# Residual loads issued by ScalarE, and logarithm and tanh touched ahead of their waits

**Profiler page.** How to read it: one execution, slowest core, us unless ns; L and a number is a source line. 1 busy time by engine, 2 the same in 40 slices (tenths; PEclk the granted TensorE clock), 3 DMA queues, 4 the chain that set the end, 5 groups by cost and what they waited for, 6 DMA issues and landing times. The chain is left out here.

```text
span 1373.0 us, 22815 instructions; the slowest of 8 cores (1340.2 to 1373.0 us)
## 1 busy us (share of the span) xinstructions
PE 1098.8 (80%) x5999; PEld 509.3 (37%) x5999; DVE 728.4 (53%) x1725; ACT 603.8 (44%) x1455; POOL 309.4 (23%) x330
## 2 busy tenths in 40 slices
PE   4599899796766658888779999968999997776762
PEld 2334344342422223333334444434555553332321
DVE  5026677674888583836424666223333332285777
ACT  2336668475663645664441111334555553121112
POOL 3101111121022323224212020212222221382310
PEclk9899999898977869898989999989999999898896
DMA  9979999997679857986989999596666669799994
GB/s 142 163 110 148 135 140 173 128 139 110 104 167 117 183 133 165 189 149 126 172 177 148 171 200 189 145 335 211 233 236 232 234 230 310 275 323 326 317 321 192
DMA packets 148087, 264.27 MB, mean 192 GB/s; under 512 B 23728, under 2 KB 77744, under 8 KB 147968
## 3 DMA queue, kind: packets, MB, share of 16 engines
q0 software_dynamic: 68256, 137.07, 56.5%
q1 hardware_dynamic: 79712, 125.74, 30.2%
HBM read 267.45 MB, written 91.75 MB: 262 GB/s over the span
## 5 line engine op out<-in xcount | busy, mean ns | idle before, releaser
L1732 PE MATMUL ps<-sdw,hsr 128*128 128x512 bf16 x512 | 128.0, 415 | 40.8 <-DVE y1r L2006 39.7
L1660 PE MATMUL ps<-wxs,xT 128*128 x632 | 153.8, 387 | 6.3 <-DMA wxs<-wb_sp 5.2
L955 ACT ACTIVATE p_b<-ps_sc,mn_sb 128x128 bf16<-128x128 f32 x256 | 91.8, 363 | 118.9 <-DVE mn_sb L1186 117.5
L1505 POOL DMA_INDIRECT xr<-y1b_sp,tok x79 | 74.8, 946 | 261.9 <-PE tr L1669 200.9
L1984 DVE TENSOR_TENSOR h<-sg,ps 128x256 bf16<-128x256 bf16 x79 | 33.3, 421 | 167.2 <-ACT sg L1756 167.2
L2011 DVE SCALAR_TENSOR_TENSOR y1r<-cg,wk,y1r 128x1024 f32<-128x1024 f32 x64 | 82.2, 1285 | 41.1 <-DMA cg<-ys_sp,slotu 37.0
L1660 PE MATMUL ps<-wxs,hT 128*128 x316 | 85.0, 393 | 22.2 <-DVE yb L1998 19.5
L343 POOL DMA_DIRECT2D ring<-x_oth x56 | 39.4, 707 | 253.8 <-PE ps_pool L487 241.2
L1732 PEld LDWEIGHTS ps<-sdw,hsr 128*128 128x128 bf16 x512 | 52.8, 105 | 116.4 <-issue 68.0
L1183 DVE COPY_PREDICATED ps_sc<-pick,ps_sc 128x256 f32<-128x256 uint32 x128 | 54.5, 426 | 75.3 <-PE ps_sc L576 74.9
L367 POOL TENSOR_TENSOR xres<-xres,outbrep 128x1024 f32<-128x1024 f32 x16 | 37.6, 2350 | 215.9 <-DMA xres<-x_own 215.9
(11 more groups left out here) (231 smaller groups left out, 2011.3 us busy)
## 6 DMA issues: line engine op xcount, KB each, us to landing
ys_sp<-yb SPq DMA_DIRECT2D x79, 512.0 KB, 3.1
ring<-x_oth POOLq DMA_DIRECT2D x56, 512.0 KB, 12.4
wb_sp<-wx_in POOLq DMA_DIRECT2D x16, 768.0 KB, 20.7
wxs<-wx_in POOLq DMA_DIRECT2D x12, 768.0 KB, 41.9
xres<-x_own SPq DMA_DIRECT2D x16, 512.0 KB, 11.7
y_sp<-y1f SPq DMA_DIRECT2D x16, 512.0 KB, 9.7
hsr<-hs_sp SPq DMA_DIRECT2D x16, 512.0 KB, 14.5
y1r<-y_sp SPq DMA_DIRECT2D x16, 512.0 KB, 11.9
```

The lines of the kernel that those rows point to most:

```text
L955: a = e.activation(out=p_b[:, G % 2, hh * 128:(hh + 1) * 128], in_=ps_sc[G % 2][:, hh * 256 + 128:hh * 256 + 256], func=AF.Exp, bias=mn_sb ...
L1505: e.indirect_dma_start(out=xr[i % 3][:], out_offset=None, in_=d["y1b_sp"], in_offset=bass.IndirectOffsetOnAxis(ap=tok[:, i:i + 1], axis=0) ...
L1660: m = e.matmul(out, x, wxs[at // 512][:, bass.DynSlice(off, 512)], start=start, stop=stop)
L1732: m = e.matmul(psd[T % 2][nh][:], hsr[:, T % 4, c, :], sdw[:, c, nh * 512:(nh + 1) * 512], start=(c == 0), stop=(c == 15))
```

**Old kernel.**

- time, median of 3: 1390.79 us (1379.23 to 1443.45)
- the profiled execution: 1374.55 us, its span 1373.0 us
- spans of the 8 cores: 1340.2 to 1373.0 us
- TensorE busy: 1098.8 us, 80% of the span
- VectorE busy: 728.4 us, 53%
- ScalarE busy: 603.8 us, 44%
- GpSimd busy: 309.4 us, 23%
- load of a residual tile: x16, 512 KB, median 11.7 us from issue to landing
- bias added to a residual tile on GpSimd: x16, 2350 ns each

**Reference program.**

```python
x = L0_attn_x                                   # [1, 16384, 1024]
x = _layernorm(x + _L0_attn_ref(x, ...))        # mixed @ out_w + out_b inside
x = _layernorm(x + _L0_ffn_ref(x, ...))         # silu(x@sg) * (x@su) @ sd + routed experts

def _layernorm(x, axis=-1, eps=1e-5):
    m = jnp.mean(x, axis=axis, keepdims=True)
    v = jnp.var(x, axis=axis, keepdims=True)
    return (x - m) / jnp.sqrt(v + eps)
```

**Change tried.** SyncE no longer waits for `y0` and no longer issues the loads of tiles 2 to 15; ScalarE issues the load of tile T + 2 at the end of `norm(T)`. At the head of `norm`, ahead of the wait for the statistics, ScalarE takes the logarithm of a constant column; at its end, for tiles 4 to 14, it takes the tanh of that column. Both results go into columns that are overwritten later.

```diff
@@ sync_a, for T in range(16)
             if T == 4:
                 store(3)
-            if T + 2 < 16:
-                e.wait_ge(y0, 2 * (T + 1))
-                load_x(T + 2)
             e.wait_ge(y1f_ok, T + 1)
             e.dma_start(out=d["y1_sp"][T], in_=y1f[:, T % 2, :]).then_inc(k.s_y1st[T % 2], 16)
@@ scalar_a
         def norm(T):
+            e.drain()
+            e.activation(out=lnv[:, T:T + 1], in_=t["epsv"][:], func=AF.Ln, bias=t["epsv"][:, 0:1])
+            e.drain()
             e.wait_ge(agg, T + 1)
             e.activation(out=lnv[:, T:T + 1], in_=mv[:, T, 1:2], func=AF.Ln, bias=t["epsv"][:, 0:1])
             e.drain()
...
             e.activation(out=y1f[:, T % 2, :], in_=y0b[:, T % 2, :], func=AF.Identity,
                          scale=rstd[:, T:T + 1], bias=nmr[:, T:T + 1]).then_inc(y1f_ok, 1)
+            if 4 <= T < 15:
+                e.activation(out=lnv[:, T + 1:T + 2], in_=t["epsv"][:], func=AF.Tanh)
+            if T + 2 < 16:
+                e.dma_start(out=xres[:, T % 2, :], in_=d["x_own"][(T + 2) * 128:(T + 3) * 128, :]
+                            ).then_inc(s_xres[T % 2], 16)
```

**Predicted.** It took a ring of TensorE, VectorE and ScalarE to bound the stage; -3 + 2 + 4 - 4 + 2 - 2 gave about -1 us, and 1383 us was set between 1374.55 and 1390.79 us, range 1368 to 1400.

**Outcome.** The edit cost 0.89% of the run time.

The changed kernel took 1387.1 us (median of 20 runs, 1375.48 to 1449.59), the kernel before 1378.92 us in the same comparison; the ratio is 1.0089 with a 95% interval of 1.0056 to 1.0122. Ratios here are of the fast runs alone, while the medians are of all runs and lie 8.2 us apart. By the ratio the change made the kernel slower by about 12 us, where about 1 us less was forecast.

A forecast was written before the change was run, and what follows sets the result against it.

The forecast's parts named there:

- +4 us early, -4 us late: Output projection to shared gate/up: tile 3's load leaves 6.5 us later, tile 13's 4 us earlier; both shifts reach TensorE.
- The early loss: Tile 3's residual load follows a normalization and leaves 6.5 us later, reaching TensorE as about +4 us.
- The late gain: Tile 13's residual load can go at 643.7 us instead of 647.84 us, reaching TensorE as about -4 us.
- The issue on ScalarE: Issuing residual loads, 0.78 and 1.91 us on SyncE's queue, now holds ScalarE, some 2 us in all on the path.
- faster landings: Residual loads on a queue without stores ahead of it should land sooner and give back about 2 us.
- hidden table loads: ScalarE's 1.28 us table loads leave the wait for a gate product: at most 9 us off, counted as -3 us.
- their own time: 27 touches of 0.29 us each are 8 us of ScalarE, of which some 2 us delay a normalization.

**Why the prediction was wrong.**

- **The main cause** is that two loads of residual rows now leave late and GpSimd's list hands the lateness on. ScalarE issues the load of tile T + 2 at the normalization of tile T, and it reaches the normalizations of tiles 5 and 9 some 20 us after VectorE has their statistics (21.4 and 18.7 us before the change), since evictions, gates and a tanh come first in its list. The load of tile 7, which SyncE issued 18.8 us before tile 5's normalization, now goes out with it; tile 11's went out 5.6 us before tile 9's. GpSimd works in order, and behind the bias of tiles 7 and 11 it has the differences from which VectorE mixes the next four tiles, whose results TensorE needs. With the loads alone moved, and no touches, the kernel took 1.0102 of the time before (1.0045 to 1.0159), and TensorE waited 20.4 us for the mixing instead of 12.0 (medians of the cores, 500 to 730 us). With the loads still as late but GpSimd's differences ahead of the bias of these two tiles, it took 1.0008 (0.9972 to 1.0045) and that wait was 8.9 us. The chain runs through GpSimd's list. At tile 7 this is clean: the stretch from tile 6 to 7 took 12.7 us before, 16.3 with the loads alone moved, 12.8 with the loads of tiles 7 and 11 put back on SyncE, and 12.8 with the differences first.

- **At tile 11** the late rows are only one part. Their bias began 10.3 us behind tile 9's normalization with the loads alone moved, 7.0 us before; with the touches it was 5.8 us in the changed kernel and 3.7 us with the touches alone. Another part is likely a collision: with the rows of tile 12 already there, GpSimd goes from the differences straight into the bias of tile 12 while VectorE mixes, and the slowest pair of mixing additions behind tile 9 took 4.35 us on all 8 cores of the changed kernel, where it took 2.77 us before. The kernel with the differences first takes away both the wait and the collision, so how the loss divides between them was not separated, nor how much that order would gain in the kernel before.

- **The step that failed** is the prediction's term for the moved loads, "+4 us early, -4 us late", which took them to cancel. It was drawn from the loads of tiles 3 and 13, by asking when each leaves and who waits for those rows; the wait that grew is not one for rows, and the tiles that mattered, 7 and 11, had no such wait before: tile 7's rows were there well ahead of its sum, so they looked free. Their cost came through what GpSimd does next. The loads moved the stretch from tile 4 to the shared expert by 210.3 - 201.7 = 8.6 us; the sum had nothing for it. That the time of 1387.1 us lies near the forecast 1383 us is luck: that figure was a point between two times of the kernel before, which then measured 1378.92 us, and the forecast difference was about -1 us where +12 us came.

- **The early loss** of 4 us did not show: from tile 0 to tile 4 the medians were 71.7 us before and 69.7 us after, inside the spread of the cores. Tile 3's load left later, as forecast, but its rows were ready sooner behind the issue: the bias began 5.1 us after it instead of 10.3 us.

- **The late gain**, forecast at 4 us, was real, larger than that, and given back. VectorE's waits for residual rows between 500 and 730 us fell from 22.4 to 6.5 us and tile 12 to 13 took 11.5 us instead of 20.3. But tile 12 to the shared expert took 68.0 us after 68.4. The stores of the hidden and the normalized tiles, for which nobody waited before, were now waited for 16.8 us (median of the cores' sums, 500 to 730 us), and 34.5 us where the differences were put ahead as well. Why these stores came to be waited for stays open. GpSimd, released sooner, issued its last weight casts closer together (the last four within 8.2 us, from 666.2 to 674.4 us, instead of 29.0 us, from 673.2 to 702.2 us, on core 1), but that does not go with the waits: the last four lay within 8.4 us at the median of the cores in the changed kernel and within 19.5 us with the differences first, where the waits were twice as long, and the core with the closest casts, 6.5 us, waited for no store.

- **The issue on ScalarE**, put at 2 us on the path, shows no cost: it took 0.34 us in its queue while the engine was in its activations. The term that was to offset it, faster landings, came about at the median: on core 1 a load landed 6.0 us after its issue instead of 11.7. Not for each tile, though: the bias of tile 10 began 11.8 us after the issue instead of 6.0.

- **The touches**, put at -3 us for hidden table loads and +2 us for their own time, did come to about nothing: with them alone the kernel took 0.9989 of the time before (0.9947 to 1.0031). Their parts were not as described. Ahead of tile 4 the logarithm's touch hid a load (tile 3 to 4 took 32.3 us instead of 34.4). Behind tiles 4 and 8 the tanh's touch delayed ScalarE's eviction of the pooled attention's projection, for which TensorE waits, by 1.28 + 0.20 us, and tile 4 to 5 took 25.4 us instead of 23.0. With no tanh touched behind these two tiles 4 to 5 took 22.4 us. These medians mix cores at two levels of TensorE's clock. Of the cores that kept the full clock there, 4 to 5 took 21.7 us before, 22.4 us without the tanh's touch behind tiles 4 and 8, and 23.8 us with the touches alone: 1.4 us are the tanh's touch, in line with its 1.48 us, and 0.7 us came with the rest of the touches.

The level shows in the gate product that follows that projection in TensorE's list. On core 1 its eight matmuls took 1.89 us in the kernel before and 3.62 us in the changed one:

```profile
530.70 1.17 PE L685 MATMUL gen<-latout,routw 128*128 128x512 bf16 x4 [3.27 <-ACT remote L990]
531.71 1.89 PE L760 MATMUL ps_fg<-y1fm,gu 128*128 128x512 bf16 x8
```
```profile
507.82 1.87 PE L682 MATMUL gen<-latout,routw 128*128 128x512 bf16 x4 [3.50 <-ACT remote L987]
509.49 3.62 PE L757 MATMUL ps_fg<-y1fm,gu 128*128 128x512 bf16 x8
```

The granted clock was 1.00 in the first (531.7 to 533.6 us) and 0.50 in the second (509.5 to 513.1 us), so 2.4 and 1.2 GHz. TensorE had waited 3.27 and 3.50 us shortly before, but the length of that pause does not decide: on core 2 of the kernel before the product fell to the lower level behind the shorter pause, and on core 5 of the changed kernel it stayed at the full level behind the longer one:

```profile
506.14 1.87 PE L685 MATMUL gen<-latout,routw 128*128 128x512 bf16 x4 [3.27 <-ACT remote L990]
507.80 3.62 PE L760 MATMUL ps_fg<-y1fm,gu 128*128 128x512 bf16 x8
```
```profile
516.80 1.17 PE L682 MATMUL gen<-latout,routw 128*128 128x512 bf16 x4 [3.50 <-ACT remote L987]
517.81 1.89 PE L757 MATMUL ps_fg<-y1fm,gu 128*128 128x512 bf16 x8
```

It fell on 4 of the 8 cores before and on 5 in the changed kernel. With the loads alone moved, whose pause is that of the kernel before, it fell on 6. What decides was not tested.

Of the whole loss, 8.6 us of the 212.8 - 201.7 = 11.1 us between tile 4 and the shared expert stand in the kernel with the loads alone. The other 2.5 us appear only with both parts together, and the touches alone had 200.1 us. One reading fits the stretches: a touch that delays tile 9's normalization gave the time back behind it while SyncE issued tile 11's load (tile 9 to 12 took 42.0 us instead of 45.7), and no longer does when the load goes out with that normalization (48.1 us). It was not tested by itself.

The load of a table is 1.28 us in every trace here. The Trainium skill, "ScalarE: Activation LUTs", section "What ACT_TABLE_LOAD costs", gives about 1283 ns for it and adds a drain of about 1380 ns. The first number agrees; the drain is in no trace here: the touch followed its load at once and the next eviction began 1.51 us after the load's start (505.48 to 506.99).

**What to carry to other kernels.**

When an issue moves from one engine's list to another's, ask for each of its iterations when the new engine reaches that place, not only for the ones whose data is waited for today: an iteration with slack can be the one that moves by 20 us. Then follow the first consumer past its own use of the data to the next thing in its list, for an in-order engine passes a late arrival on to work that never needed it. Where a prefetch is late and can't be moved, put the consumer's other work ahead of its wait. Look as well at what a load that arrives earlier sets off: here a bias addition that starts sooner runs beside another engine's work and slows it.

**What the hardware showed that was not expected.**

An issue on ScalarE's queue overlapped its own activations (0.34 us within an activation of 1.24 us). The median load landed sooner once ScalarE issued it, 6.0 us instead of 11.7 on core 1, but not every one. From the issue to the start of the bias it was 10.5 us instead of 19.9 for tile 15 and 4.0 instead of 14.2 for tile 4, but 11.8 instead of 6.0 for tile 10 and 8.9 instead of 4.9 for tile 8, where GpSimd also had the differences to finish. Whether the queue or the moment of the issue makes the difference was not separated.

VectorE's pair of additions that mix two heads took, with the loads alone moved, 1.29 us alone, 2.77 us while GpSimd ran the differences, and 4.36 us while GpSimd changed from the differences to the bias addition of 2.51 us. The Trainium skill, "SBUF — State Buffer", section "SBUF: two separate sides", says that a VectorE operation with two SBUF inputs and a GpSimd operation that reads SBUF share a pair of ports under a lock held for a whole instruction, so that the loser is blocked until it ends. By that rule the extra 3.07 us would be the wait for such an instruction, and the trace agrees in kind: the pair ended (628.45 us) after GpSimd's addition had (627.89 us). The 2.51 us of that addition do not fill the 3.07 us; the last of the differences may hold the rest.
